# Thirty-two rows of a second gather on SyncE's queue, and a gather of 96 partitions on GpSimd

**Profile.** How to read it: one execution, slowest core, us unless ns; L and a number is a source line. 1 busy time by engine, 2 the same in 40 slices (tenths; PEclk the granted TensorE clock), 3 DMA queues, 4 the chain that set the end, 5 groups by cost and what they waited for, 6 DMA issues and landing times.

```text
span 2950.0 us, 65701 instructions
## 1 busy us (share of the span) xinstructions
PE 2505.6 (85%) x10278; PEld 1246.1 (42%) x10278; DVE 2247.2 (76%) x8965; ACT 1869.7 (63%) x4482; POOL 2167.9 (73%) x2279
## 2 busy tenths in 40 slices
PE   8888898888888888888888888888888888888765
PEld 4444344444444444444443444444444443444322
DVE  2688787877877878777787777878778777778776
ACT  4666666666666666666666666666666666666543
POOL 0777777777777777777777777777777777777776
PEclk9999899899999999999999999989999999999876
DMA  1777777777777777777777777777877777777776
GB/s 55 211 240 237 242 244 237 232 243 239 241 244 228 242 241 238 241 245 223 245 238 242 241 243 225 244 238 239 244 231 238 241 238 241 244 223 236 238 237 188
DMA packets 291696, 684.16 MB, mean 232 GB/s; under 512 B 46549, under 2 KB 129254, under 8 KB 291302
## 3 DMA queue, kind: packets, MB, share of 16 engines
q0 software_dynamic: 181760, 595.74, 66.3%
q1 hardware_dynamic: 109542, 85.07, 9.3%
HBM read 621.83 MB, written 58.79 MB: 231 GB/s over the span
## 4 chain that ended last, share of the span: by engine, by line
POOL 19%; DMA 19%; issue 17%; DVE 17%; PE 15%; ACT 9%; SPq 2%; DVEq 1%; ACTq 1%; POOLq 0%
POOL patch L353 19%; DMA patch<-patches,idx 19%; DVE partial L789 9%; ACT partial L375 6%; PE gramian L845 4%; DVE summed L789 3%; PE turned L809 3%; PE conv L817 2%; PE acc L855 2%; SPq L285 1%; PE small L835 1%; ACT relu L388 1%; ACT tT L409 1%; PE side L883 1%; ACT xg L396 1%
## 5 line engine op out<-in xcount | busy, mean ns | idle before, releaser
L353 POOL DMA_INDIRECT patch<-patches,idx x2272 | 2167.2, 954 | 768.0 <-issue 552.2
L789 DVE SCALAR_TENSOR_TENSOR partial<-patch,weight,partial 128x128 f32<-128x128 f32 x4544 | 1312.0, 347 | 592.5 <-ACT partial L375 590.5
L375 ACT ACTIVATE partial<-patch,weight 128x128 f32<-128x128 f32 x2272 | 704.1, 358 | 549.3 <-DMA patch<-patches,idx 454.6
L809 PE MATMUL turned<-ident,summed 128*128 128x128 f32 x2304 | 559.7, 322 | 339.0 <-DVE summed L789 317.2
L789 DVE SCALAR_TENSOR_TENSOR summed<-patch,weight,partial 128x128 f32<-128x128 f32 x2272 | 666.2, 337 | 0.0
L817 PE MATMUL conv<-sample,wconv 128*128 128x512 f32 x1152 | 655.7, 654 | 0.0
L809 PEld LDWEIGHTS turned<-ident,summed 128*128 128x128 f32 x2304 | 311.1, 145 | 802.9 <-DVE summed L789 542.1
L845 PE MATMUL gramian<-xg 128*128 128x512 f32 x1024 | 600.5, 671 | 2.0 <-ACT relu L388 1.9
L855 PE MATMUL acc<-sim,tT 128*128 128x512 f32 x1024 | 539.2, 609 | 20.8 <-DVE scaled L582 20.0
L383 ACT ACTIVATE sample<-turned 128x512 f32<-128x512 f32 x576 | 339.6, 590 | 330.3 <-PE turned L809 328.9
L388 ACT ACTIVATE relu<-gramian 128x512 f32<-128x512 f32 x512 | 304.8, 595 | 133.0 <-PE gramian L845 132.8
(11 more groups left out here) (93 smaller groups left out, 1490.2 us busy)
## 6 DMA issues: line engine op xcount, KB each, us to landing
patch_rows<-patches SPq DMA_DIRECT2D x4096, 2.0 KB
patch<-patches,idx POOLq DMA_INDIRECT x2272
patches<-xT SPq DMA_DIRECT2D x128, 256.0 KB
out_dram<-result SPq DMA_DIRECT2D x64, 256.0 KB, 4.1
x_in<-x_dram SPq DMA_DIRECT2D x31, 512.0 KB
patches<-xT SPq DMA_DIRECT2D x64, 128.0 KB
wconv<-w_conv_dram SPq DMA_DIRECT2D x1, 576.0 KB, 4.8
x_in<-x_dram SPq DMA_DIRECT2D x2, 256.0 KB, 3.0
```

Of the source, the lines that this page charges most:

```text
L353: nc.gpsimd.indirect_dma_start(patch[:, g % RING, j, :], None, tables[par], bass.IndirectOffsetOnAxis(ap=idx[:, par, col:col + 1], axis=0) ...
L375: last = nc.scalar.activation(partial[:, g % 2, j, :], patches_of(g, j)[:, 0:P], ACT.Copy, scale=weight[:, par, 0, col:col + 1])
L789: nc.vector.scalar_tensor_tensor(out=summed[:, g % SUMS, j, :] if c == 3 else partial[:, g % 2, j, :], in0=patches_of(g, j)[:, CORNER_AT[c ...
L809: last = nc.tensor.transpose(turned[:, j * P:(j + 1) * P], summed[:, g % SUMS, j, :], ident[:])
```

**Timings so far.**

| what | value |
|---|---|
| time, median of 3 runs | 2949.32 us (2949.11 to 2949.65) |
| the profiled execution: its own time, its span | 2951.78 us, 2950.0 us |
| granted TensorE clock, mean | 0.927 of full speed |
| TensorE busy | 2505.6 us (85%) |
| VectorE busy | 2247.2 us (76%) |
| GpSimd busy | 2167.9 us (73%), 2272 gathers |
| ScalarE busy | 1869.7 us (63%) |
| software DMA queue (GpSimd's gathers) | 595.74 MB, 66.3% of 16 engines' span |
| hardware DMA queue (SyncE's) | 85.07 MB, 9.3% |

**Computes.**

```python
x = x + _L0_conv_ref(_gn(x), conv_w, conv_b)     # cosine similarity, relu squared, mixing
x = x + _L1_conv_ref(_gn(x), w_conv, w_p, b_p, w_m, b_m, w_ad, b_ad)

# _L1_conv_ref: per pixel and tap, four corners at positions that are computed from the data
idx = (qx.astype(jnp.int32) * Wp + qy.astype(jnp.int32)).reshape(b, -1)
out = jax.vmap(lambda xf, i: xf[:, i])(x_flat, idx)
...
x_off = g_lt * gather(q_lt_x, q_lt_y) + g_rb * gather(q_rb_x, q_rb_y) \
      + g_lb * gather(q_lt_x, q_rb_y) + g_rt * gather(q_rb_x, q_lt_y)
x_off = x_off * mm
return conv2d(x_off, w_conv, None, ks, 0)        # 3x3, stride 3: one 128x128 product per tap
```

**Modification.** SyncE gathers partitions 96 to 127 of the third gather of group 17 too, in a fifth portion of 32 rows into a tile of their own (patch_more), after the four portions and ahead of the store and the table of the next image. GpSimd's gather there takes 96 partitions, with one more wait (on the image before) and one more count ahead of it. The row of indices has 160 entries in place of 128; TensorE makes the 32 new ones with one more small product. Group 17 waits for five counts of rows in place of four.

```diff
@@ -158,7 +158,9 @@
         weight = sb("weight", [P, 2, 4, NT * TAPS])
         patch = sb("patch", [P, RING, GROUP, 4 * P])
         patch_rows = sb("patch_rows", [P, 4 * P])
-        idx_row = sb("idx_row", [1, P], U32)
+        patch_more = sb("patch_more", [P, 4 * P])
+        idx_row = sb("idx_row", [1, P + ROWS_AT_ONCE], U32)
+        FULL = P - ROWS_AT_ONCE
         summed = sb("summed", [P, SUMS, GROUP, P])
         sample = sb("sample", [P, 3, HALF])
         result = sb("result", [P, 2, HALF])
@@ -189,7 +191,7 @@
         stats_admitted, groups_admitted = sem("stats_admitted"), sem("groups_admitted")
         table_ends, table_written = sem("table_ends"), sem("table_written")
         gathered = [sem(f"gathered{r}") for r in range(RING)]
-        rows_gathered = [sem(f"rows_gathered{k}") for k in range(P // ROWS_AT_ONCE)]
+        rows_gathered = [sem(f"rows_gathered{k}") for k in range(P // ROWS_AT_ONCE + 1)]
         rows_admitted = sem("rows_admitted")
         indices_turned, indices_ready = sem("indices_turned"), sem("indices_ready")
         first_products = sem("first_products")
@@ -217,6 +219,8 @@
 
         def patches_of(g, j):
 
+            if (g, j) == (NG - 1, GROUP - 2):
+                return patch_more[:]
             return patch_rows[:] if by_rows(g, j) else patch[:, g % RING, j, :]
 
         def gathers_until(i, g):
@@ -282,7 +286,9 @@
                         idx_row[0:1, p0:p0 + LOADED], engines=[mybir.EngineType.SP], min_val=0,
                         max_val=2 * P * (FRONT + HP * WP), skip_runtime_bounds_check_because="positions are clipped")
                     for p, row in enumerate(rows):
-                        sp.dma_start(patch_rows[p0 + p:p0 + p + 1, :],
+                        place = p0 + p if quarter < P // ROWS_AT_ONCE else p0 + p - ROWS_AT_ONCE
+                        dst = patch_rows if quarter < P // ROWS_AT_ONCE else patch_more
+                        sp.dma_start(dst[place:place + 1, :],
                                      numbers[:, bass.ds(row, 4 * P)]).then_inc(rows_gathered[quarter], 16)
 
             def write_table(m, par, part):
@@ -312,6 +318,7 @@
                 if "C" in stages:
                     gather_rows(i, par, 2)
                     gather_rows(i, par, 3)
+                    gather_rows(i, par, 4)
                     store(i, 0)
                 if "B" in stages:
 
@@ -324,7 +331,7 @@
                     sp.wait_ge(result_written[h], 16 * B)
                 sp.wait_ge(stats_admitted, 2 * B)
                 sp.wait_ge(rows_admitted, 3 * B)
-                sp.wait_ge(groups_admitted, NG * B)
+                sp.wait_ge(groups_admitted, (NG + 1) * B)
 
             schedule(sp, start, body, tail)
 
@@ -350,9 +357,13 @@
                         if by_rows(g, j):
                             continue
                         col = (GROUP * (g // TAPS) + j) * TAPS + g % TAPS
+                        full = FULL if (g, j) == (NG - 1, GROUP - 2) else P
+                        if full < P:
+                            need(pool, partial_sums, 3 * GROUP * NG * i)
+                            pool.sem_inc(groups_admitted, 1)
                         nc.gpsimd.indirect_dma_start(
-                            patch[:, g % RING, j, :], None, tables[par],
-                            bass.IndirectOffsetOnAxis(ap=idx[:, par, col:col + 1], axis=0),
+                            patches_of(g, j)[0:full, :], None, tables[par],
+                            bass.IndirectOffsetOnAxis(ap=idx[0:full, par, col:col + 1], axis=0),
                         ).then_inc(gathered[g % RING], 16)
 
             schedule(pool, lambda: None, body, lambda: None)
@@ -596,7 +607,7 @@
                 dve.wait_ge(indices_turned, m + 1)
                 for arrived in rows_gathered:
                     need(dve, arrived, 16 * ROWS_AT_ONCE * m)
-                nc.vector.tensor_scalar(idx_row[:], small[0:1, 0:P], float(FRONT), 2.0 * P, ALU.add,
+                nc.vector.tensor_scalar(idx_row[:], small[0:1, 0:P + ROWS_AT_ONCE], float(FRONT), 2.0 * P, ALU.add,
                                         ALU.mult).then_inc(indices_ready, 1)
 
             def position_step(at):
@@ -874,7 +885,9 @@
             def turn_indices(m, rows_before):
                 pe.wait_ge(b_vector, after(B_VECTOR, "flat", m))
                 pe.wait_ge(row_copied, rows_before)
-                nc.tensor.transpose(small[0:1, 0:P], flat[:, NT - 1, TAPS - 1:TAPS], ident[:]).then_inc(indices_turned, 1)
+                nc.tensor.transpose(small[0:1, 0:P], flat[:, NT - 1, TAPS - 1:TAPS], ident[:])
+                nc.tensor.matmul(small[0:1, P:P + ROWS_AT_ONCE], flat[:, NT - 2, TAPS - 1:TAPS], ident[:, FULL:P],
+                                 start=True, stop=True).then_inc(indices_turned, 1)
 
             def predict(taps):
                 for k in taps:
```

**Estimate beforehand.** The prediction took GpSimd's gathers to bound the kernel; a delayed table would stall it 6.5 us per image, 200 us over 31 boundaries, less the shorter gather's saving: 3145 us, range 3050 to 3190.

**Outcome.** The edit cost 6.5% of the run time.

The changed kernel takes 3139.92 us (3138.11 to 3143.41), against 2949.22 us for the kernel before, measured beside it: a ratio of 1.0655, interval 1.0641 to 1.0669, or 191 us more. The forecast was 3145 us.

The account below looks back on a forecast made before the run.

Parts of the forecast that it names:

- GpSimd bounds the kernel: GpSimd's 71 gathers per image, 0.954 us each with some 0.30 us of issue between, take all of an image's 88.9 us.
- The table is delayed by about 14.6 us and has no slack to absorb it: On SyncE's queue, 32 row transfers ahead of the next image's table delay it about 14.6 us; idle time lies behind it.
- The row of indices comes 15.5 us after GpSimd's image ends, less what VectorE catches up, 13 us: Between images, row numbers lag GpSimd's end by 15.5 us; less VectorE's catching up, two successive stalls sum to 13 us.
- The table lands 1.6 us after its last issue: At the image boundary, 1.6 us of landing follows the table's last write; with the new rows the table takes 88.3 us.
- Two successive gaps add up to one sum: GpSimd's stalls before two successive images together equal the row numbers' lag less VectorE's catching up: 13 us, 6.5 per image.
- 6.5 us at 31 boundaries, less the saving: Stalls of 6.5 us per image over 31 boundaries between images add 200 us; less the shorter gather's saving, 3145 us.
- The sums: Whole-kernel times by one sum: 3145 us as forecast, 3050 where the lag falls to 7 us, 3190 where all stays.
- The shorter gather saves up to 10 us: One gather in 71 loses a quarter of its rows: at best 0.3 us per image, some 10 us in all, perhaps nothing.

**Why the prediction was right in its mechanism, with terms that missed and balanced.**

The main cause of the 191 us: SyncE issues its queue in order, and 32 more row transfers (15.6 us with the loading of their addresses) ahead of the next image's table (in HBM, from which all its gathers read) make GpSimd, which bounds the kernel with 71 gathers per image, wait for that table at the start of every image. The gap there went from 0.35 to 6.80 us. It is the place in the queue that costs: 32 transfers of the same size into a tile that nobody reads, in the kernel before, made it 3151.95 us ahead of the table and 2963.33 us behind it, against 2948.88 us without. At all 31 boundaries of the changed kernel the first gather started 0.9 us after the table's last write had landed.

- *GpSimd bounds the kernel.* This held. Its gathers of one image took 89.07 us before and 88.73 after; its gaps make up the loss.
- *The table is delayed by about 14.6 us and has no slack to absorb it.* The size was near: from the end of the row of indices (the addresses of SyncE's rows, which VectorE writes) to the first table write it was 66.1 us before (1425.60 to 1491.68) and 81.7 after (1417.73 to 1499.43), 15.6 more. The slack was right in substance and wrongly read: it is about 2.1 us in the mean (the table's last packet ended 3.4 us ahead of the first gather, and 1.3 us is the distance where a gather waits for it), far less than the delay. The prediction took the gathers at 1410.38 and 1499.28 for the first of an image because their waits name VectorE's idx and frac; both images begin five gathers later, at 1416.64 and 1505.60. That name is only what happened to end nearby. Counting 71 gathers per image from the first one would have shown it.
- *The row of indices comes 15.5 us after GpSimd's image ends, less what VectorE catches up, 13 us.* This step failed, by the same misreading: the lag is 9.1 us before, and it didn't shrink, 9.6 us after. The engines did catch up: of the lag VectorE stood idle for 2.5 us in the mean after, 0.1 before, and ScalarE began the products of the image's last group 0.8 us after the image's last gather had landed, 2.4 before. But that gather landed 4.5 us after its instruction had ended, 2.4 before (by the trace's DMA packets, means over 31 images), now that the table's writes were in flight beside it, and the two offset each other. In the kernel after, ScalarE waits for it (timeline, start us, us, instruction, idle before):

```profile
1413.37 0.66 ACT L386 ACTIVATE partial<-patch,weight 128x128 f32<-128x128 f32 x2 [0.82 <-DMA patch_more<-patches,idx]
```

- *The table lands 1.6 us after its last issue.* This was read off the wrong boundary too. The first gather starts 5.0 us after the end of the last issue in the mean, where it waits for the table (5.3 us at the boundary 1409.90 to 1415.16).
- *Two successive gaps add up to one sum.* This held: lag 9.56 + 92.79 from the row of indices to the first gather after next - 88.73 of gathers is 13.6 us, twice 6.8. With half as many rows ahead of the table (3041.94 us) the gaps alternate, short ones of 0.3 to 2.5 us and long ones of 5.0 to 6.7. That the predicted sum, 13 us, was near is in part luck: a lag read too long and a landing read too short fell on the two sides of one wrong boundary, and the 2.5 us taken off for VectorE, which the lag didn't give, were about as large as the slack that the prediction left out.
- *6.5 us at 31 boundaries, less the saving.* The sums don't all take off the same saving: 3145 us takes off some 5 us, 3050 some 8, and 3190 none. With the measured 6.45 us per boundary and 0.34 us less of gathers per image the sum is 189 us.
- *The shorter gather saves up to 10 us.* By the instruction it saves 1: that took 0.915 us for 96 partitions and 0.946 for 128. With the 32 rows left out altogether (2948.30 us) the kernel is as fast as before (2948.88 us). The Trainium skill's page "DMA: Bandwidth & Descriptors", section "Anatomy of one DMA — SWDGE (gpsimd) path", says that many descriptors can be emitted before their incremental cost shows; by that, a gather with fewer rows saves little, and the trace agrees with its 31 ns for 32 rows.

That a gather's 0.95 us isn't the time of its data is seen in the 3.7 us from issue to landing. The Trainium skill's page "Perfetto Trace Analysis", section "DMA Instruction — SWDGE (GPSIMD)", says that the profiler ends such an instruction when its last descriptor is written and not when the data have moved; the trace agrees, 0.95 against 3.7 us.

**What to carry to other kernels.**

Before work is moved to a queue that seems idle, find on which side of its next deadline the idle time lies: SyncE waited 15 us per image for its indices, but behind the table, and nothing put ahead of the table could use it. Where a delayed transfer starts a stage whose end starts the next queue of transfers, the loss per round is a share of the delay, here 6.45 of 15.6 us, and the sum around the loop gives it. And moving a quarter of a gather away saves only what is paid by the row, here 3% of the instruction; what moving a whole gather would bring was not measured. To find where a round of a loop begins, count its instructions; the name behind an idle time can be that of a bystander.

**What the runs showed of the hardware.**

- The time of GpSimd's gather hardly hangs on its partitions: 0.915 us for 96, 0.928 for 112, 0.946 for 128, with 0.30 us between. A row on SyncE's queue took 0.44 us (14.16 us for 32, one of their two loads of addresses included), so a row costs SyncE some 450 times the 1 ns that leaving it out saves on GpSimd.
- The landing of the table's writes went with what else moved: their last packet ended 3.8 us after the last issue in the changed kernel, where GpSimd's gathers pause, and 5.2 us after in the kernel before, where they don't (means over 31 images).
- The other way round, an image's last gather landed 4.5 us after its instruction's end in the changed kernel, where the table's writes were in flight beside it, and 2.4 us after in the kernel before, where they weren't. With half as many rows it was 4.3 us ahead of gaps of over 4 us and 2.4 us ahead of gaps of under 1 us. With the fifth portion left out, so that the table came in time, it was 2.1 us. That the table's writes cause it is the likely reading, as it goes with them in each of these.
